# Softmax attention: the weights of two heads per transposing DMA, output projections at heads 6 and 7

**Profile.** The page is one execution under the profiler, slowest core; times in us unless marked ns, Lnnn a source line. Parts: engine busy times, 40 slices in busy tenths (PEclk is TensorE's granted clock), DMA queues, the critical chain, the costliest instruction groups (busy, mean ns, idle before and its releaser), DMA issues.

```text
span 4286.6 us, 54049 instructions; the slowest of 8 cores (4265.4 to 4286.6 us)
## 1 busy us (share of the span) xinstructions
PE 3230.4 (75%) x16736; PEld 1449.3 (34%) x16736; DVE 1664.2 (39%) x3015; ACT 1014.2 (24%) x1642; POOL 1309.8 (31%) x1607
## 2 busy tenths in 40 slices
PE   0676599996765989937899047739999767499994
PEld 0232244442322434414444013314444323144441
DVE  6565421215553212133454355643211356432112
ACT  2343120103441211013332134412111144211110
POOL 2555231215552312022110035533312355333110
PEclk9887799998777999957999568869999888699997
DMA  6457390934573918052000525649556155596444
GB/s 136 74 99 113 35 115 10 82 54 74 99 115 33 117 14 79 7 118 43 1 1 1 128 41 96 101 55 104 55 50 86 34 96 99 64 93 65 45 42 157
DMA packets 888672, 303.13 MB, mean 71 GB/s; under 512 B 854550, under 2 KB 854806, under 8 KB 888396
## 3 DMA queue, kind: packets, MB, share of 16 engines
q0 software_dynamic: 394272, 137.63, 31.3%
q1 hardware_dynamic: 494124, 162.03, 19.2%
HBM read 304.77 MB, written 16.79 MB: 75 GB/s over the span
## 4 chain that ended last, share of the span: by engine, by line
PE 60%; SPq 13%; DMA 9%; DVE 7%; issue 5%; ACT 3%; POOL 3%; DVEq 0%; ACTq 0%; POOLq 0%
PE PS L835 28%; PE PS L824 15%; SPq L388 7%; PE PS L777 5%; DMA a_ofm<-a_otm 4%; PE PS L978 2%; PE PS L728 2%; POOL m_nrm L607 2%; PE PS L1004 2%; DMA n_xio<-x 2%; SPq L404 1%; SPq L401 1%; SPq L412 1%; PE PS L748 1%; PE PS L992 1%
## 5 line engine op out<-in xcount | busy, mean ns | idle before, releaser
L835 PE MATMUL PS<-m_ln,m_w1b 128*128 128x512 bf16 x5504 | 1210.3, 382 | 14.5 <-DVE m_ln L1256 7.8
L835 PEld LDWEIGHTS PS<-m_ln,m_w1b 128*128 128x128 bf16 x5504 | 540.6, 98 | 678.7 <-issue 40.3
L824 PE MATMUL PS<-m_w2b,m_h 128*128 128x512 bf16 (+1 forms) x2816 | 632.7, 384 | 41.3 <-DMA m_w2b<-b2hl 41.3
L728 PE MATMUL PS<-a_wqkv,a_xs 128*128 128x512 bf16 x1536 | 425.0, 406 | 278.1 <-DMA a_xs<-a_cast 259.9
L1190 DVE SCALAR_TENSOR_TENSOR m_h<-PS,c_b1a,m_gbf 128x512 bf16<-128x512 f32 (+1 forms) x352 | 264.0, 750 | 885.3 <-ACT m_gbf L1472 885.3
L594 POOL DMA_DIRECT2D m_w1b<-fw x352 | 311.8, 891 | 963.7 <-PE PS L835 944.1
L1138 DVE TENSOR_REDUCE a_mx<-PS 128x1 f32<-128x640 f32 (+4 forms) x512 | 377.9, 739 | 508.1 <-PE PS L749 380.3
L1449 ACT ACTIVATE a_ex<-PS,a_mx 128x640 bf16<-128x640 f32 (+4 forms) x512 | 369.3, 725 | 603.0 <-DVE a_mx L1138 451.3
L1472 ACT ACTIVATE m_gbf<-PS,c_b1g 128x512 bf16<-128x512 f32 (+1 forms) x352 | 241.8, 687 | 968.2 <-PE PS L835 968.1
L563 POOL TENSOR_TENSOR a_at<-a_at,c_maskf 128x256 bf16<-128x256 bf16 (+1 forms) x512 | 310.4, 607 | 518.6 <-DMA a_at<-a_ex 518.0
L777 PE MATMUL PS<-a_wo,a_ofm 128*128 128x512 bf16 x512 | 230.3, 604 | 312.9 <-DMA a_ofm<-a_otm 312.9
(11 more groups left out here) (140 smaller groups left out, 2771.8 us busy)
## 6 DMA issues: line engine op xcount, KB each, us to landing
m_w1b<-fw POOLq DMA_DIRECT2D x336, 256.0 KB, 6.2
m_w2b<-fw POOLq DMA_DIRECT2D x84, 256.0 KB, 8.0
n_xio<-x SPq DMA_DIRECT2D x32, 512.0 KB, 5.2
a_wqkv<-fw_qkv POOLq DMA_DIRECT2D x32, 384.0 KB, 19.3
a_at<-a_ex SPq DMA_TRANSPOSE x512, 2.6
x2spill<-c_X SPq DMA_DIRECT2D x16, 512.0 KB, 31.2
n_xio<-x2spill SPq DMA_DIRECT2D x16, 512.0 KB, 4.8
y<-c_X SPq DMA_DIRECT2D x16, 512.0 KB, 9.9
```

The lines of the kernel that those rows point to most:

```text
L728: i = e.matmul(reg, self.xs[:, t % 2, fc, off:off + 128], self.wqkv[:, fc, col:col + 512], start=(fc == 0), stop=(fc == NF - 1))
L824: i = e.matmul(reg, self.h2[0:kj, j, tt * 128:(tt + 1) * 128], self.w2b[0:kj, j, oh * 512:(oh + 1) * 512], start=(j == 0), stop=(j == NH - 1))
L835: i = e.matmul(reg, w[:, fc, :], self.ln2[:, fc, off:off + 512], start=(fc == 0), stop=(fc == NF - 1))
```

**Old kernel.**

- time, median (lowest): 4284.08 us (4282.8)
- profiled execution: time, span of the slowest core: 4288.1 us, 4286.6 us
- busy: PE, DVE, POOL, ACT: 75%, 39%, 31%, 24%
- weight transposes `a_at<-a_ex`: number, issue to landing: 512, 2.6 us
- transposes `a_xs<-a_cast` (1024 columns), issue to landing: 3.3 us
- DVE in 250 to 400 us, mean of one: max L1138, square sum L1129, rotation L1117 and L1121, residual L1157: 821, 1209, 681, 680, 680 ns
- DVE there: reciprocal L1145, normalisation L1149: 172, 425 ns
- POOL there: mask L563: 668 ns

**Computes.**

```python
def _layer(x, wqkv, qs, ksc, wo, lg, lb, w1, b1, w2, b2):
    h = shift_token(x)
    q, k, v = jnp.split(h @ wqkv, 3, axis=-1)        # 8 heads of 64
    q, k = rotary_xpos(l2norm(q) * qs, l2norm(k) * ksc)
    o = local_attention(q, k, v)                     # mask: (i < j) | (i > j + 512)
    x = x + o @ wo
    h = layernorm(shift_token(x)) * lg + lb
    a, g = jnp.split(h @ w1 + b1, 2, axis=-1)
    return x + (a * gelu(g)) @ w2 + b2
...
x = x + 0.5 * ffn(layernorm(x))                      # two layers
x = x + linear_attention(layernorm(x))
x = x + 0.5 * ffn(layernorm(x))                      # two layers
```

**Modification.** The weights of two neighbouring heads lie side by side in `ex` and `at` (1280 columns), and one transposing DMA and one GpSimd mask serve both. `ex` has 3 such pairs instead of 4 heads, `at` 4 pairs instead of 6 heads. The weighted sum follows 6 heads after the scores instead of 5. The projections of k, q and v move from heads 2 to 7 to heads 0 to 5, the output projection from heads 0 and 1 to heads 6 and 7 of the same tile step, and what belongs to them on the other engines moves along. Semaphores `a_pd4` and `a_pd5` go, and the weighted sum indexes `at` by pair.

```diff
-NEX = 4
-NAT = 6
-LAV = 5
+NEX = 3
+NAT = 4
+LAV = 6
...
         self.xs = a.put("xs", [128, 2, NF, 144], BF16)
         self.cast = a.put("cast", [128, 2, D], BF16)
         self.qf = a.put("qf", [128, 2, 512], BF16)
-        self.ex = a.put("ex", [128, NEX, 640], BF16)
-        self.at = a.put("at", [128, NAT, 640], BF16)
+        self.ex = a.put("ex", [128, NEX, 1280], BF16)
+        self.at = a.put("at", [128, NAT, 1280], BF16)
         self.mx = a.put("mx", [128, 8], F32)
         self.c1 = a.put("c1", [128, 1024], F32)
         self.c2 = a.put("c2", [128, 1024], F32)
...
         g0 = cl * NT
         for t in range(-2, NT + 1):
             for h in range(FH):
-                i = t * FH + h - 1
-                if 0 <= i < NT * FH:
-                    self.sp_pT(e, g0 * FH + i)
+                j = (t * FH + h) // 2 - 1
+                if h % 2 == 0 and 0 <= j < NT * FH // 2:
+                    self.sp_pT(e, g0 * FH // 2 + j)
                 if h == 6 and 0 <= t - 1 < NT:
                     self.sp_oT(e, g0 + t - 1)
-                if h == 3 and 0 <= t + 1 < NT:
+                if h == 2 and 0 <= t + 1 < NT:
                     self.sp_qkT(e, cl, t + 1)
                 if h == 4 and t + 3 < NT:
                     self.sp_xT(e, cl, t + 3)
                 if h == 0 and t == -2:
                     self.sp_xT(e, cl, 0)
 
-    def sp_pT(self, e, i):
-        s = self.sems
-        m = len(ktiles(i // FH % NT))
-        if i >= NAT:
-            e.wait_ge(s["a_av"], i - NAT + 1)
-        e.wait_ge(s["a_ex"], i + 1)
-        e.dma_start_transpose(out=self.at[:, i % NAT, 0:m * 128].rearrange("p (c u) -> p c u", u=128),
-                              in_=self.ex[:, i % NEX, 0:m * 128]).then_inc(s[f"a_pd{i % NAT}"], 16)
+    def sp_pT(self, e, j):
+
+        s = self.sems
+        m = len(ktiles(j // 4 % NT))
+        if j >= NAT:
+            e.wait_ge(s["a_av"], 2 * (j - NAT) + 2)
+        e.wait_ge(s["a_ex"], 2 * j + 2)
+        e.dma_start_transpose(out=self.at[:, j % NAT, 0:m * 256].rearrange("p (c u) -> p c u", u=128),
+                              in_=self.ex[:, j % NEX, 0:m * 256]).then_inc(s[f"a_pd{j % NAT}"], 16)
 
     def sp_oT(self, e, g):
         s = self.sems
...
         self.pool_cast(e, cl, 1)
         for t in range(-2, NT + 1):
             for h in range(FH):
-                i = t * FH + h - LAV + 1
-                if 0 <= i < NT * FH:
-                    self.pool_mask(e, g0 * FH + i)
-                if h == 6 and 0 <= t + 2 < NT:
+                j = (t * FH + h - LAV) // 2 + 1
+                if h % 2 == 0 and 0 <= j < NT * FH // 2:
+                    self.pool_mask(e, g0 * FH // 2 + j)
+                if h == 3 and t + 2 < NT:
                     self.pool_add(e, cl, t + 2, 1)
-                if h == 0 and 0 <= t + 1 < NT:
-                    self.pool_add(e, cl, t + 1, 0)
-                if h in (1, 2) and 0 <= t + 1 < NT:
-                    self.pool_mul(e, g0 + t + 1, 2 - h)
-                if h == 3 and t + 4 < NT:
+                if h == 6 and t + 2 < NT:
+                    self.pool_add(e, cl, t + 2, 0)
+                if h in (0, 1) and 0 <= t + 1 < NT:
+                    self.pool_mul(e, g0 + t + 1, 1 - h)
+                if h == 2 and t + 4 < NT:
                     self.pool_cast(e, cl, t + 4)
                 if h == 5 and t + 2 < NT - 1:
                     self.pool_xcol(e, cl, t + 2)
...
         e.tensor_tensor(self.qpb[:, r].rearrange("p (h u) -> p h u", u=64), self.qs[:, r].rearrange("p (h u) -> p h u", u=64),
                         self.rn[:, g % 2, 2, k * 8:k * 8 + 8].unsqueeze(2).broadcast_to([128, 8, 64]), ALU.mult).then_inc(s["a_mul"], 1)
 
-    def pool_mask(self, e, i):
-
-        s = self.sems
-        m = len(ktiles(i // FH % NT))
-        e.wait_ge(s[f"a_pd{i % NAT}"], 16 * (i // NAT + 1))
+    def pool_mask(self, e, j):
+
+        s = self.sems
+        m = len(ktiles(j // 4 % NT))
+        e.wait_ge(s[f"a_pd{j % NAT}"], 16 * (j // NAT + 1))
+        b = self.at[:, j % NAT, 0:m * 256].rearrange("p (h c u) -> p h c u", h=2, u=128)
+        k = self.maskf[:].rearrange("p (c u) -> p c u", u=128)
         if m == 5:
-            b = self.at[:, i % NAT, :].rearrange("p (c u) -> p c u", u=128)[:, 0:5:4, :]
-            k = self.maskf[:].rearrange("p (c u) -> p c u", u=128)[:, 0:5:4, :]
+            b, k = b[:, :, 0:5:4, :], k[:, 0:5:4, :].unsqueeze(1).broadcast_to([128, 2, 2, 128])
         else:
-            b, k = self.at[:, i % NAT, (m - 1) * 128:m * 128], self.maskf[:, 512:640]
+            b, k = b[:, :, m - 1, :], k[:, 4:5, :].broadcast_to([128, 2, 128])
         e.tensor_tensor(b, b, k, ALU.mult).then_inc(s["a_at"], 1)
 
     def pool_mlp(self, e, cl):
...
                 i = t * FH + h
                 if 0 <= i < n:
                     self.pe_s(e, cl, g0 * FH + i)
-                if h < 2 and 0 <= t - 2 < NT:
-                    self.pe_wo(e, cl, t - 2, h)
-                if h >= 2 and t + 2 < NT:
-                    self.pe_qkv(e, cl, t + 2, h // 2 - 1, h % 2)
+                if h < 6 and t + 2 < NT:
+                    self.pe_qkv(e, cl, t + 2, h // 2, h % 2)
+                if h >= 6 and 0 <= t - 2 < NT:
+                    self.pe_wo(e, cl, t - 2, h - 6)
                 if 0 <= i - LAV < n:
                     self.pe_av(e, g0 * FH + i - LAV)
         for oh in range(2):
...
         out = []
         for t in range(-2, NT + 1):
+            out += [(t + 2, u) for u in range(2, 5) if t + 2 < NT]
             out += [(t - 2, u) for u in range(2) if 0 <= t - 2 < NT]
-            out += [(t + 2, u) for u in range(2, 5) if t + 2 < NT]
         return out + [(NT - 1, 0), (NT - 1, 1)]
 
     def pe_prj_wait(self, e, cl, t, u):
...
                 e.wait_ge(s["a_vc"], g + 1)
             if g:
                 e.wait_ge(s["a_nrm"], 2 * g - 1 + h // 4)
-        e.wait_ge(s["a_at"], i + 1)
+        e.wait_ge(s["a_at"], i // 2 + 1)
         for c, kt in enumerate(kts):
-            x = e.matmul(self.avb[h // 4][:, h % 4 * 65:h % 4 * 65 + 65], self.at[:, i % NAT, c * 128:(c + 1) * 128],
+            x = e.matmul(self.avb[h // 4][:, h % 4 * 65:h % 4 * 65 + 65], self.at[:, i // 2 % NAT, (i % 2 * len(kts) + c) * 128:(i % 2 * len(kts) + c + 1) * 128],
                          self.v1[:, kt, h * 65:(h + 1) * 65], start=(c == 0), stop=(c == len(kts) - 1))
         x.then_inc(s["a_av"], 1)
...
                 i = t * FH + h
                 if 0 <= i < n:
                     self.dve_max(e, g0 * FH + i)
-                if h == 0 and 0 <= t + 1 < NT:
-                    self.dve_ssq(e, g0 + t + 1)
-                if h == 1 and 0 <= t - 1 < NT:
+                if h == 6 and t + 2 < NT:
+                    self.dve_ssq(e, g0 + t + 2)
+                if h == 2 and 0 <= t - 1 < NT:
                     self.dve_nrm_av(e, g0 + t - 1, 0)
-                if h in (1, 2) and 0 <= t - 2 < NT:
-                    self.dve_res(e, cl, t - 2, h - 1)
+                if h in (7, 0) and 0 <= t - 2 - (h == 0) < NT:
+                    self.dve_res(e, cl, t - 2 - (h == 0), 1 - h // 7)
+                if h in (2, 3) and t + 2 < NT:
+                    self.dve_rot(e, cl, t + 2, 1, h - 2)
+                if h == 6 and 0 <= t - 1 < NT:
+                    self.dve_nrm_av(e, g0 + t - 1, 1)
                 if h in (4, 5) and t + 2 < NT:
-                    self.dve_rot(e, cl, t + 2, 1, h - 4)
-                if h == 5 and 0 <= t - 1 < NT:
-                    self.dve_nrm_av(e, g0 + t - 1, 1)
-                if h in (6, 7) and t + 2 < NT:
-                    self.dve_rot(e, cl, t + 2, 0, h - 6)
+                    self.dve_rot(e, cl, t + 2, 0, h - 4)
+        self.dve_res(e, cl, NT - 2, 1)
         for oh in range(2):
             self.dve_res(e, cl, NT - 1, oh)
...
         for t in range(-2, NT + 1):
             for h in range(FH):
                 i = t * FH + h - 1
+                if h == 2 and t + 2 < NT:
+                    self.act_sq(e, cl, t + 2, 1)
                 if h == 4 and t + 2 < NT:
-                    self.act_sq(e, cl, t + 2, 1)
-                if h == 6 and t + 2 < NT:
                     self.act_sq(e, cl, t + 2, 0)
                 if 0 <= i < n:
                     self.act_exp(e, g0 * FH + i)
-                if h == 0 and 0 <= t + 1 < NT:
-                    self.act_v(e, cl, t + 1)
-                if h == 1 and 0 <= t + 1 < NT:
-                    self.act_rn(e, g0 + t + 1)
+                if h == 6 and t + 2 < NT:
+                    self.act_v(e, cl, t + 2)
+                if h == 7 and t + 2 < NT:
+                    self.act_rn(e, g0 + t + 2)
 
     def act_sq(self, e, cl, t, k):
         s, g = self.sems, cl * NT + t
...
     def act_exp(self, e, i):
         s = self.sems
         m = len(ktiles(i // FH % NT))
-        if i >= NEX:
-            j = i - NEX
+        j = i // 2 - NEX
+        if j >= 0 and i % 2 == 0:
             e.wait_ge(s[f"a_pd{j % NAT}"], 16 * (j // NAT + 1))
```

(4 more changed lines are left out.)

**Forecast.** VectorE was to bind the full tile at about 13.7 us, plus 1 us of stops: 14.7. About 205 us from 48 full tiles and 30 from 16 short ones gave 4284 - 235 = about 4050 us, range 3970 to 4150.

**After the run.** Change in run time: -5.6%.

| | before | after |
|---|---|---|
| time | 4282.8 and 4284.08 us | 4041.51 to 4047.21 us |
| ratio after/before | | 0.9441 (95% interval 0.9414 to 0.9469) |
| span and mean granted clock, core 1 | 4265.4 us, 0.865 | 4028.8 us, 0.892 |
| `a_at<-a_ex`: number, median issue to landing | 512, 2.6 us | 256, 3.5 to 3.6 us |

By the ratio the change saves 4284 x 0.0559 = 239 us.

The account below looks back on a forecast made before the run.

Parts of the forecast that it names:

- the six that the prediction counts: Output projection in the attention stages: gets six heads more slack, so its 4.8 us stop a tile goes.
- its account of the stop: TensorE before the output projection: 4.8 us stop a tile goes, with most of the slow matmuls behind it (1.7 us).
- The full tile: Attention stages, tile of eight heads: 19.05 us before, 14.7 after, 4.3 saved, about 205 us for 48 tiles.
- The short tiles: 16 short tiles of the attention stages: some 2 us saved each, 30 us in all.
- The end of a stage: Last full tile of each attention stage: counted among the 48 full tiles, each saving 4.3 us.
- VectorE then binds: Full attention tile after the change: VectorE's 13.1 us of work sets the pace, with gaps about 13.7 us.
- about 10 us a tile: SyncE's queue of transpose issues: falls from about 15 us to this, with a pair issued in 1.25 us.
- four issues fewer would free it: SyncE's queue: paired transposes take four issues away, from eight weight transposes and four others at 1.2 us each.
- The rival: SyncE's issue grows to 2.4 us, queue stays 15 us a tile, TensorE waits for masks: about 4330 us; no separate chance.
- an estimated 3.9: Landing of a pair's transposing DMA: 3.9 us for 1280 columns, against 3.3 for 1024 and 2.6 for 640.

**Why the prediction held, and which steps missed.**

**The main cause.** The kernel went from 4284 to about 4044 us (ratio 0.9441), because TensorE's stop before each output projection, 4.8 us in a tile of 19 to 20, went away with the slow matmuls behind it, and the full tiles of the four attention stages fell from 19.8 to 14.3 us. Two things had to go for that: SyncE's queue of transpose issues, which stood between the last normalisation of the head output and its transposing DMA, and the output projection's place, only three heads behind that normalisation. With the projections moved but one transpose per head the kernel took 4167 us (120 us saved): the stop before the output projection was gone, but SyncE waited for nothing in 100 us, its twelve issues took 16.8 us and held the full tile at 17.1 us on the average, and TensorE stopped for activations that came late out of the queue. With the pairs but the projections in their old place it took 4141 to 4146 us (144 us saved): the queue had room, and TensorE still stopped 2.9 us a tile before the output projection (full tile 16.9 us). In the kernel before, the transpose of the head output was issued 4.4 to 5.3 us after the last normalisation had ended, in that run 1.0 to 2.0 us after it (three tiles of core 1 each), and in both the projection began within 0.5 us of the landing. The two parts together saved 239 us. The split is rough: both runs share the weighted sum's delay of six heads, which was not run alone, and which moves the last normalisation one head closer to the old place of the projection. For the same reason the projection gained five heads of slack and not the six that the prediction counts: it moved by six, the normalisation behind it by one.

**The forecast of 4050 us for about 4044 held**, and so did its account of the stop: gone (38.3 us in 150 us before, 0.9 us in 100 after, and that for VectorE), and the projection's matmuls down from 595 to 401 ns. The granted clock of the full tiles rose from 0.83 to 0.95, a mix of the 1.2 and 2.4 GHz levels: before, TensorE stood idle for 4.9 us ahead of one projection, the granted clock was 0.50, the lower level, in the 5.4 us behind that stop, and 0.98 in the 8.8 us after them. The Trainium skill, "TensorE: Matmul & The Clock Gate", Part 1 on the clock gate, has the array at 1.2 GHz by default and after idling, and at 2.4 GHz once busy; the trace agrees, as the projection's matmuls ran at 631 ns in the median behind the stop, while the same shape in the k, q and v projections ran at 379.

**The full tile was mis-sized on both sides.** The tile before was taken as 19.05 us from 63 maxima in 150 us and measured 19.8; the tile after was put at 14.7 and measured 14.3. So a full tile saved 5.5 us instead of 4.3, 242 us in the eleven full tiles of each of the four stages.

**The short tiles were put too high**: the first four of a stage saved 0.3 us a tile in the first stage (62.4 to 61.1 us) and 1.2 to 1.4 in the others, some 17 us in all instead of the 30 forecast.

**The end of a stage was counted as a saving and was a loss.** The last full tile with what follows it took 33.2 us before and 39.0 after in the first stage, 32.9 and 39.3 in the second, and 2 and 4.5 us more in the other two, some 19 us in all. There eight loads of 256 KB of MLP weights are in flight, and a pair landed after 9 us in the median instead of 3.5 (one head of the kernel before: about 6 instead of 2.6); TensorE waited 15.8 us for masked weights in the last 35 us of the first stage, against 3.6 in its last 36 us before the change. That the loads are the reason was not isolated. So 242 us from the full tiles and 17 from the short ones, less 19 at the ends, make 240, where the forecast had 205 and 30: the errors all but cancel, and that 4050 lies so close to 4044 is in part luck.

**The step that failed is that VectorE then binds.** It was put at 13.1 us of work a tile by adding up durations, with the tile at 13.7 for it. The durations overlap: in after VectorE was busy 102.81 us for 69 maxima, 11.9 us a tile, and TensorE 103.58 us, 12.0 a tile. With the row maximum taken over the first 256 columns alone (422 ns instead of 820, about 3.2 us less a tile) the kernel took 4046 to 4070 us, no less than after. VectorE does pace the tile that repeats at 13.9 us: TensorE waited 13.3 us in 120 for its products and residuals, and with the full maximum but the transpose of a pair cut from 1280 to 1024 columns, the rest left out of the weighted sum, the tile stayed at 13.9 (kernel 4031 to 4036 us). But the transposes stand at the same height. With the short maximum TensorE's waits for them rose from 3.6 to 13.0 us in the same 120. Issuing the activations' transpose two heads earlier, with the same short maximum, only moved the wait to another (12.3 to 1.3 us for the activations, 0.7 to 12.9 for the masked weights), at 4036 and 4046 us. The short maximum together with the cut to 1024 columns gave the lowest time, 4022 to 4029 us, some 20 us below after (on another chip, the intervals overlapping), of which the cut alone may be half; TensorE was then busy 110 of 120 us. So the new tile has two limits side by side at 13.9 us, and TensorE's own 12.0 us close below them.

**SyncE was not as free as reckoned.** Its queue was put at about 10 us a tile, from 1.25 us for a pair. A pair was issued in 1.33 us in the median but 1.4 to 1.54 on the average of a stage's full tiles, and 0.15 us passed between one issue and the next; in 250 to 350 us SyncE waited only 13.4 us, so the queue was taken for the other 87%, 12 to 13 us a tile. Nor had it been quite full before: SyncE waited 22.9 us in 150 for exponentials, which leaves 16 us of a tile for its twelve issues and not 15. That four issues fewer would free it did hold, as the issue of 1280 columns costs hardly more than that of 640 (1.20 us). The rival, an issue that grows with the columns to 2.4 us, is refuted by these values; issues of that length are single ones, or lie at a stage's end. A pair landed after 3.5 to 3.7 us in the median, against an estimated 3.9; the longest of 250 to 350 us took 10.8.

**What to carry to other kernels.**

When an engine stops before one operation, ask both questions of its input: whether the queue that fetches it is full, and how many steps lie between its making and its use; here each answer alone gave about half. A DMA whose issue costs the same for twice the columns is best made larger, and a step's distance is best set by moving work that nobody waits for. Durations added up for an engine show where it could bind, not that it alone does: take some of its work away and see whether another wait fills the gap. The Trainium skill, "DMA: Bandwidth & Descriptors", section "Silent corruption: two transposing streams in flight at once", warns that transposes issued from two engines must not be in flight together, so giving half of them to a second queue is no easy way to free the first; no run here tried it.

**What the runs showed of the hardware.**

The issue of a transpose on SyncE took 1.2 us for 640 columns, 1.22 to 1.35 us for 1024, and 1.33 us in the median for 1280: nearly a fixed price.

Transposes took longer to issue and to land while weights were being loaded. The pairs of the changed kernel in its second attention stage, core 1, first in 1000 to 1122 us, then in 1126 to 1150 us, while the MLP's first weights (eight loads of 256 KB, issued from 1124 us on) are on their way:

```profile
L389 SPq DMA_TRANSPOSE a_at<-a_ex x35: 1297/1325/2179, 1001.5 to 1119.8; - x35
DMA to landing us min/median/max: 3.3/3.5/5.3
L389 SPq DMA_TRANSPOSE a_at<-a_ex x5: 2647/3506/4137, 1126.8 to 1144.4; - x5
DMA to landing us min/median/max: 8.6/9.9/11.5
```

So it is in all four stages of that core: outside these loads no transpose took over 2.8 us to issue or over 5.4 us to land, beside them issues took up to 5.0 and landings up to 11.5 us. In the kernel before, with one head per DMA, the issues beside the same loads stayed at 2.2 us or less and the landings at 8.4 us or less. That the loads are the cause is read from this coincidence; no run moved them. Single issues of 2 to 2.7 us also stand outside the loads, in the kernel before too (2.2 to 2.7 us), and their cause stays open.
